# Moving the copy of the attention values out of PSUM from VectorE to ScalarE

## The diff under test

In slot 2 the copy of the values from PSUM to `Vd`, with the waits for the values and for the earlier store of `Vd`, leaves VectorE's stream and stands in ScalarE's, after the turned weights of pair 0 and before the third key copy. The second key copy goes from slot 2 to slot 1, behind the copy of the queries. The first key copy stays in slot 0 and the third in slot 2.

```diff
@@ ScalarE, attend
                             act.activation(QT[:, o, :, :].rearrange("p j n -> p (j n)"),
                                            queries_at(l, i), ACT.Copy,
                                            scale=float(C // nh) ** -0.5).then_inc(a_qe, 1)
+                            if nh == 12:
+                                key_slot(1)
                         if s == 2 and on(0):
                             rise(i, 1)
                             turned(i, 0)
+                        if s == 2 and on(1):
+                            wait(a_v, i + 1)
+                            if on(0):
+                                written = (g * LAYER_QUADS + l * NQ + i.index + 1) * 16
+                                act.wait_ge(s_vw, written if i.static else act.snap(written))
+                            dh = C // nh
+                            dense = Vd[:, 0:QUAD * (C + nh)].rearrange("p (h j n) -> p h j n", j=QUAD, n=dh + 1)
+                            act.activation(dense[:, :, :, 0:dh], Vps.rearrange("p (j h n) -> p h j n", j=QUAD, n=dh),
+                                           ACT.Copy).then_inc(a_vd, 1)
                         if s == 2 and nh == 12 and on(1):
-                            key_slot(1)
                             key_slot(2).then_inc(a_ke, 1)
@@ VectorE, attend
-                    dense = Vd[:, 0:QUAD * (C + nh)].rearrange("p (h j n) -> p h j n", j=QUAD, n=dh + 1)[:, :, :, 0:dh]
@@
-                        if s == 2 and on(1):
-                            wait(a_v, i + 1)
-                            if on(0):
-                                written = (g * LAYER_QUADS + l * NQ + i.index + 1) * 16
-                                dve.wait_ge(s_vw, written if i.static else dve.snap(written))
-                            made = Vps.rearrange("p (j h n) -> p h j n", j=QUAD, n=dh)
-                            dve.tensor_copy(dense, made).then_inc(a_vd, 1)
                         if s == 2 and on(0):
                             bias_and_max(2)
```

## The program it belongs to

```python
qkv = (xw @ qkv_w + qkv_b).reshape(b, n, 3, NUM_HEADS, hd).transpose(2, 0, 3, 1, 4)
q, k, v = (qkv[0], qkv[1], qkv[2])
q = q * hd ** (-0.5)
attn = jnp.einsum('bhnd,bhmd->bhnm', q, k) + bias + mask
attn = jax.nn.softmax(attn, axis=-1)
out = jnp.einsum('bhnm,bhmd->bhnd', attn, v).transpose(0, 2, 1, 3).reshape(b, n, c)
return out @ proj_w + proj_b
```

## Where the time went without the edit

| what | before |
|---|---|
| median time, us | 7762.99 (7760.24 to 7762.99) |
| profiled execution: its own time, span, us | 7769.24, 7767.2 |
| TensorE matmul busy | 7330.6 us, 94% |
| VectorE busy | 6106.5 us, 79% |
| ScalarE busy | 4892.0 us, 63% |
| GpSimd busy | 5306.4 us, 68% |

### One profiled run, no edit

One profiled execution on the slowest core, in us unless ns is written; L12 is line 12 of the kernel. 1 busy time (PEld: TensorE's weight loads), 2 busy tenths in 40 slices (PEclk: granted clock), 3 DMA queues, 4 the chain that ended last, 5 costly groups with the idle time before them and its releaser, 6 DMA issues.

```text
span 7767.2 us, 310302 instructions
## 1 busy us (share of the span) xinstructions
PE 7330.6 (94%) x109682; PEld 5706.9 (73%) x109682; DVE 6106.5 (79%) x18129; ACT 4892.0 (63%) x8745; POOL 5306.4 (68%) x6567
## 2 busy tenths in 40 slices
PE   7999999999899999999989999999998999999999
PEld 5777777777677777777767777777776777777777
DVE  7868778778786877867878687786787878778677
ACT  5747657467674755746767475674677747567467
POOL 6947657577894766757788475674778857567577
PEclk9999999999999999999999999999999999999999
DMA  2101101010110110101012011010101201011010
GB/s 69 40 6 34 46 18 33 6 43 10 31 46 23 34 44 20 33 5 45 7 34 61 8 34 41 24 33 6 45 3 37 58 11 33 13 27 31 10 43 25
DMA packets 310200, 227.63 MB, mean 29 GB/s; under 512 B 217471, under 2 KB 305858, under 8 KB 306730
## 3 DMA queue, kind: packets, MB, share of 16 engines
q1 hardware_dynamic: 308098, 216.88, 10.5%
q10 hardware_dynamic: 1670, 5.22, 0.2%
HBM read 117.62 MB, written 104.37 MB: 29 GB/s over the span
## 4 chain that ended last, share of the span: by engine, by line
POOL 35%; issue 26%; PE 23%; DVE 7%; POOLq 4%; DVEq 2%; ACT 1%; ACTq 0%
POOL S L683 17%; PE ps L1111 8%; PE ps L1084 8%; POOL G L673 7%; POOL xn L699 4%; POOL rstd L655 4%; DVE xn L1298 2%; DVE bst L1137 2%; PE ps L1098 2%; DVE x L1460 1%; PE ps L929 1%; DVEq L1298 1%; PE ps L961 1%; POOL mv L726 1%; DVE agg L1145 1%
## 5 line engine op out<-in xcount | busy, mean ns | idle before, releaser
L683 POOL TENSOR_TENSOR S<-S,mx 113x588 f32<-113x588 f32 (+1 forms) x2048 | 2057.3, 1008 | 901.1 <-DVE mx L1340 885.5
L806 ACT ACTIVATE S<-S 113x588 f32<-113x588 f32 (+1 forms) x2048 | 1246.3, 609 | 832.8 <-POOL S L683 817.4
L988 PE MATMUL ps<-turn,S 113*123 113x113 f32 (+2 forms) x8704 | 1331.0, 278 | 102.6 <-ACT PT L811 73.5
L1340 DVE TENSOR_REDUCE mx<-S 113x12 f32<-113x588 f32 (+1 forms) x2048 | 1359.6, 664 | 70.7
L811 ACT ACTIVATE PT<-ps 123x490 f32<-123x490 f32 (+1 forms) x2048 | 1049.1, 512 | 458.2 <-PE ps L988 440.3
L988 PEld LDWEIGHTS ps<-turn,S 113*123 113x123 f32 (+2 forms) x8704 | 925.7, 167 | 515.8 <-ACT PT L811 328.6
L1084 PEld LDWEIGHTS ps<-w,G 128*98 128x98 f32 x12288 | 1152.4, 168 | 159.5 <-issue 87.0
L1084 PE MATMUL ps<-w,G 128*98 128x96 f32 (+1 forms) x12288 | 1153.5, 250 | 0.0
L1111 PE MATMUL ps<-h,w 97*128 97x392 f32 x3072 | 1124.7, 503 | 9.1 <-ACT G L894 9.1
L1337 DVE TENSOR_TENSOR S<-ps,bias 113x588 f32<-113x588 f32 (+1 forms) x1536 | 964.9, 628 | 182.2 <-PE ps L977 130.7
L961 PEld LDWEIGHTS ps<-Va,PT 123*49 123x49 f32 (+1 forms) x18432 | 756.2, 125 | 327.0 <-ACT PT L811 256.9
(11 more groups left out here) (106 smaller groups left out, 12175.6 us busy)
## 6 DMA issues: line engine op xcount, KB each, us to landing
v_between<-Vd SPq DMA_DIRECT2D x384, 165.4 KB
Va<-v_between SPq DMA_DIRECT2D x768, 41.3 KB
Vb<-v_between SPq DMA_DIRECT2D x768, 27.6 KB
v_between<-Vd SPq DMA_DIRECT2D x128, 153.1 KB
Vl<-v_between SPq DMA_DIRECT2D x256, 76.6 KB
out_dram<-x SPq DMA_DIRECT2D x15, 1176.0 KB
x<-x_dram SPq DMA_DIRECT2D x14, 1176.0 KB
mask<-mask_dram SPq DMA_DIRECT2D x258, 37.5 KB
```

Source lines behind the costliest of these rows:

```text
L683: pool.tensor_tensor(v, v, m, ALU.subtract).then_inc(a_sub, 1)
L806: act.activation(S[:, p, 0:nh * N], S[:, p, 0:nh * N], ACT.Exp).then_inc(a_exp, 1)
L988: last = pe.transpose(ps[0:rows, PT_BANK, PAIR * b:PAIR * b + TOK], S[:, p, at:at + rows], turn[:, :])
L1340: dve.reduce_max(mx[:, s, 0:nh], S[:, s, 0:n].rearrange("p (h k) -> p h k", k=N), axis=AX.X).then_inc(a_mx, 1)
```

## Expected

Steady attention was taken as bound by a loop through VectorE, GpSimd, ScalarE and TensorE, with the values' copy off it. A gain of 0 to 0.02 us in 512 steps, taken as 3 us, gave 7760 us, range 7730 to 7786.

## Measured

New time over old: 0.9976, so close to no change.

| kernel | median, us | runs | ratio to before |
|---|---|---|---|
| before | 7763.42 (7758.24 to 7776.86) | 14 | |
| after | 7745.58 (7743.02 to 7750.96) | 14 | 0.9976 (0.9969 to 0.9984) |

The change makes the kernel 17.8 us or 0.24% faster. The profiled execution of after took 7743.57 us, its span is 7741.6 us (before: 7769.24 and 7767.2). A difference between the two traces holds these 7.8 us too.

The account below looks back on a forecast made before the run.

Parts of the forecast that it names:

- the likeliest time: Whole kernel: 7760 us predicted, from a gain of 3 us taken out of 0 to 10 us.
- The case with the highest chance: Whole kernel: time stays within 0.2% of before, chance 0.54.
- faster by over 0.2%: Whole kernel: the change makes it faster by more than 0.2%, chance 0.27.
- the sum: Gain per attention step between 0 and 0.02 us, over 512 steps 0 to 10 us.
- The values' copy is not on the loop: Steady attention, layers 0 to 2: VectorE's 0.56 us copy fills a wait that stays, so removing it gains nothing.
- In layer 3 the bias may start 0.1 us earlier: Layer 3 attention: shorter scores may allow this, but GpSimd is busy with its own chain; counted as zero.
- The second key copy fits into a gap of ScalarE in slot 1: ScalarE in attention: the moved copy needs about 0.53 us and the gap has 0.80 us.
- The values' copy is no longer than the key copy that it replaces: ScalarE, slot 2: at 0.48 us, third key copy ends about 2634.10, not 2634.14; TensorE's transposes start up to 0.05 us earlier.
- That side of the loop has slack: ScalarE's third key copy and TensorE's transposes behind it: little of the up to 0.05 us earlier start counts.
- The term of 3 us: Gain taken for the whole kernel, from 0 to 0.02 us a step over 512 steps.
- The rival: ScalarE, slot 2: 0.15 us more, 0.07 us a step in 384 steps, 27 us, 7790 us; slower by over 0.2%: 0.19.

## Afterwards

### Why the prediction was right or wrong

The time, 7745.6 us, lies within the range of 7730 to 7786, and the direction of the likeliest time (7760, 3 us below 7763) is right. The size is not: 17.8 us in place of 3. The case with the highest chance, within 0.2%, narrowly did not come (0.24%, with an interval of 0.16 to 0.31%); faster by over 0.2% had 0.27. A third of the gain came from an effect that the prediction did not consider, so that the time lies in the range says little for the sum.

**The main cause.** The larger part is the moved key copy. The second of ScalarE's three key copies left slot 2 and a shorter copy took its place, so the last key copy ends about 0.1 us earlier, and in layer 0 TensorE's transposes wait for it. With the change in place and VectorE's stream kept as long as before by bare semaphore increments, the kernel took 7752.4 us, 12.0 less than the kernel before beside it (7764.4). Of these, 5.4 us are seen in 27 steady attention steps of layer 0 over the four groups (281.4 us in place of 282.8 in each) and 1.7 in those of layer 1; over all 32 steps that is about 8 us, an estimate. Those of layers 2 and 3 stayed within 0.1 us in each group. With the key copy alone moved, the kernel took 7740.8 us and the 27 steps of layer 0 277.15; with the values' copy alone moved, it took 7877.0.

The other 5.8 of the 17.8 us come only when instructions are taken out of VectorE's stream (6.8 us between the medians of the full change and of the kernel with the stream kept). This moved VectorE's later loops, and the MLP steps changed without a change in their code: over 27 steps layer 2 went from 129.0 to 126.5 us and layer 1 from 128.1 to 129.6, in every group, and both went back with the stream kept. In the traces these two make only 4.3 us over four groups, and other stretches take as much back, so the way from the moved loops to the 6.8 us is in part open.

- *The values' copy is not on the loop, so taking it off VectorE gains nothing in layers 0 to 2.* Right. In layer 1 the bias starts 0.11 us behind the scores, as it did (0.12) with the copy in front. VectorE waits 1.07 us there instead. With the key copy moved and the values' copy left on VectorE the kernel was 11.5 us faster than with both moved and VectorE's stream kept in place (7740.8 against 7752.4).
- *In layer 3 the bias may start 0.1 us earlier, which counts as nothing, and the copy fits into a wait of ScalarE.* Right: it starts 0.15 us behind the scores in place of 0.23, and 27 steps take 189.8 us in both kernels. (These steps alternate between 6.75 and 7.37 us; the 6.8 of the prediction is the shorter of the two, the mean is 7.0. In layer 0 the mean is 10.5, not 10.4.)
- *The second key copy fits into a gap of ScalarE in slot 1, and the values are ready when ScalarE comes to them.* Right: in layer 1 it runs from 2607.69 to 2608.28, ahead of the exponential at 2608.45, and the values' copy follows the copy in front of it without a wait.
- *The values' copy is no longer than the key copy that it replaces, so the transposes start up to 0.05 us earlier.* Right in kind, and too small. In layer 0 they start 0.10 us earlier (1.57 us after the copy of the turned weights in place of 1.67): the values' copy holds ScalarE for 0.37 us, where 0.48 was assumed.
- *That side of the loop has slack, so little of it counts.* This step failed for layer 0. It was read in layer 1, where TensorE idled only 0.02 us before the transposes, and carried over. In layer 0 TensorE stood 0.29 us before them with ScalarE's key copy as the releaser. A saving of 0.1 us there gave 0.05 us a step, and one of 0.46 us, with the key copy alone moved, gave 0.21. The term of 3 us, of a sum between 0 and 10, should have been about 8.
- *The sum holds only the steps that the change touches.* This is an omission of the same size: the instructions behind them in VectorE's stream moved, and with the stream kept the gain is 5.8 us smaller. In the kernel before, 63 increments that do no work, put at VectorE's start, were enough to save 8.4 us (7756.0 against 7764.4).
- *The rival: scattered writes and the computed wait make ScalarE slower, which gives 7790 us.* It did not come. The copy takes 0.48 to 0.49 us on ScalarE, where it took 0.56 on VectorE. Its 7790 us lay outside the range that was given, whose end was 7786.

About 4 of the 12.0 us of the moved work (12.0 less 8) are not assigned to a stretch, and TensorE's clock has a part in the whole that is not separated. In the traces the ends of layer 0's attention were 11.1 us shorter with the full change, where the clock fell deeper before (granted 0.71 in two groups, against 0.93 at the lowest after). The mean clock of whole runs points the same way: it was 0.993 or more in 13 of 14 runs of the full change, in 3 of 11 with VectorE's stream kept, and in 3 of the 41 of the kernel before that ran beside the experiments. At 0.993, the kernel before took 7757.5 to 7760.5 us, the one with the stream kept 7748.2 to 7750.8, and the full change 7743.0 to 7748.9 (7745.7 in the mean), so at one clock the full change is some 13 us faster and not 17.8. That is a comparison of runs and not an experiment. With both parts of the change in place and VectorE's stream kept, one end of layer 0's attention took 31.2 us, so moving the work does not prevent the fall; and filling the idle wait ahead of it in both kernels kept the clock full there and left them 18.5 us apart, with other stretches changed. The clock's share stays open.

### What to carry to other kernels

Read the slack of a wait in each stage where the change acts; TensorE waited 0.29 us for ScalarE's key copy in one layer and not at all in the next, in the same code. When a change has two parts, run each alone: here one part alone gained 23.6 us, and the two together 17.8. And when a change of this size (0.1 to 0.3%) takes instructions out of an engine's stream or puts some in, measure also with the stream's length kept by instructions that do no work, since stages behind it can move by as much as the change itself.

### What the runs showed of the hardware

The time of a rolled loop depended on where it lies in VectorE's stream. The MLP loop of two steps held the same VectorE operations in all kernels, and 27 steps took 126.5 or 129.0 us in layer 2, or 126.6, 128.1 and 129.6 us in layer 1, with the positions of the loop. In layer 2 the visible part is idle time "for issue" of 0.57 or 0.68 us before the first normalization of the loop's turn, and 0.30 or 0.48 us of TensorE ahead of its transposes. In layer 1 the same idle time of VectorE was 0.58, 0.70 and 0.68 us for the three times, so it does not order them, while TensorE's was 0.32, 0.45 and 0.54. The Trainium skill, "Advanced Engine Details and Errata", section "ISA Cache", states that an engine's instruction cache has two lines of 256 instructions. No run here ties the 0.11 us between 0.57 and 0.68 to it, and why one position is better stays open.

ScalarE copied the 98x384 values from PSUM in 0.49 us in the median and VectorE in 0.56, into the same scattered layout.
